# Half of the second layer's batches go from dense experts to gathered one-expert tiles at the end

**Trace summary.** How to read it: one execution, slowest core, us unless ns; L and a number is a source line. 1 busy time by engine, 2 the same in 40 slices (tenths; PEclk the granted TensorE clock), 3 DMA queues, 4 the chain that set the end, 5 groups by cost and what they waited for, 6 DMA issues and landing times.

```text
span 5940.0 us, 78093 instructions
## 1 busy us (share of the span) xinstructions
PE 4598.7 (77%) x18810; PEld 3470.3 (58%) x18811; DVE 2353.9 (40%) x7015; ACT 1654.3 (28%) x3984; POOL 3086.8 (52%) x3206
## 2 busy tenths in 40 slices
PE   3565565655556579999878899888988898898888
PEld 2444444444444446666567777676767676776767
DVE  5333333333333332222254444444444444344342
ACT  2444344444444322222211211111111111211212
POOL 5777777777777700000175455546555455356440
PEclk8878888787877889999989999999999999999999
DMA  5333333333333321221343233323323232233230
GB/s 177 102 102 102 102 102 102 102 100 102 101 102 102 102 67 69 76 76 70 126 134 91 76 89 89 87 78 96 88 84 88 73 89 82 64 88 98 72 77 9
DMA packets 241919, 540.12 MB, mean 91 GB/s; under 512 B 62481, under 2 KB 102555, under 8 KB 241380
## 3 DMA queue, kind: packets, MB, share of 16 engines
q0 software_dynamic: 150528, 411.24, 24.4%
q1 hardware_dynamic: 77652, 107.15, 5.4%
q10 hardware_dynamic: 13200, 14.94, 0.8%
HBM read 461.00 MB, written 72.09 MB: 90 GB/s over the span
## 4 chain that ended last, share of the span: by engine, by line
PE 58%; POOL 17%; issue 11%; DVE 6%; DVEq 4%; DMA 2%; ACT 2%; POOLq 0%; ACTq 0%; SPq 0%
POOL G L211 17%; PE bank L321 17%; PE bank L776 13%; PE bank L787 11%; PE bank L745 6%; PE bank L729 3%; PE bank L718 3%; PE bank L315 2%; DVE S L256 2%; DMA G<-table,idx_slot 2%; PE bank L676 1%; PE bank L664 1%; PE bank L751 1%; DVEq L195 1%; DVE acc L275 1%
## 5 line engine op out<-in xcount | busy, mean ns | idle before, releaser
L211 POOL DMA_INDIRECT G<-table,idx_slot x3136 | 3039.0, 969 | 1845.4 <-issue 952.5
L321 PE MATMUL bank<-G,S 128*128 128x264 f32 (+1 forms) x7040 | 2031.0, 441 | 951.4 <-DVE S L250 437.7
L321 PEld LDWEIGHTS bank<-G,S 128*128 128x128 f32 x7040 | 1461.1, 217 | 1406.5 <-issue 970.1
L776 PE MATMUL bank<-qT,wx 128*128 128x256 f32 x3200 | 816.4, 414 | 150.2 <-issue 149.7
L600 ACT ACTIVATE qh<-bank,b1e 128x256 f32<-128x256 f32 x800 | 335.1, 470 | 2020.7 <-PE bank L776 2020.7
L275 DVE TENSOR_TENSOR acc<-acc,bank 128x264 f32 (+1 forms) x880 | 374.2, 425 | 1220.9 <-PE bank L321 1132.7
L776 PEld LDWEIGHTS bank<-qT,wx 128*128 128x128 f32 x3200 | 659.6, 209 | 272.5 <-issue 166.0
L787 PE MATMUL bank<-wx,qh 128*128 128x256 f32 x3200 | 738.2, 384 | 25.8 <-issue 20.8
L256 DVE SCALAR_TENSOR_TENSOR S<-iota,rel_node,bank 128x128 f32<-128x128 f32 x1760 | 496.0, 343 | 479.3 <-PE bank L315 449.4
L787 PEld LDWEIGHTS bank<-wx,qh 128*128 128x128 f32 x3200 | 610.8, 193 | 119.3 <-issue 30.0
L231 ACT ACTIVATE G<-G,w_e 128x256 f32<-128x256 f32 x1568 | 666.6, 496 | 0.0
(11 more groups left out here) (172 smaller groups left out, 2288.9 us busy)
## 6 DMA issues: line engine op xcount, KB each, us to landing
table<-Y SPq DMA_DIRECT2D x200, 256.0 KB, 2.0
G<-table,idx_slot POOLq DMA_INDIRECT x3136, 2.8
typ_rows<-in_typ_flat SPq DMA_DIRECT2D x392, 48.0 KB
wx<-in_W ACTq DMA_DIRECT2D x16, 512.0 KB, 13.9
wx<-in_x SPq DMA_DIRECT2D x5, 1280.0 KB, 13.4
table<-acc SPq DMA_DIRECT2D x5, 1280.0 KB, 7.0
x_dram<-wx SPq DMA_DIRECT2D x25, 256.0 KB, 2.2
q<-x_dram SPq DMA_DIRECT2D x25, 256.0 KB
```

The lines of the kernel that those rows point to most:

```text
L211: pool.indirect_dma_start(G[:, k, j, 0:D], None, table[:, :], bass.IndirectOffsetOnAxis(ap=idx_slot[:, k, j:j + 1], axis=0),).then_inc(gat ...
L321: last = pe.matmul(ps[:, 0:width], S[:, slot, j, :], G[:, k, j, 0:width], start=(j == 0), stop=(j == 3))
L776: mm = pe.matmul(bank[4 + u][:, v * TOK:(v + 1) * TOK], W1e[:, e, k, f * P:(f + 1) * P], qT[:, k, :], start=(k == 0), stop=(k == KD - 1))
```

**Old kernel.**

- time, median of 3 runs: 5940.28 us (5939.06 to 5944.47)
- span of the profiled execution: 5940.0 us
- TensorE busy: 4598.7 us (77%)
- VectorE busy: 2353.9 us (40%)
- ScalarE busy: 1654.3 us (28%)
- GpSimd busy: 3086.8 us (52%)
- chain that ended last: PE 58%, POOL 17%, issue 11%, DVE 6%, DVEq 4%, DMA 2%, ACT 2%

**Task.**

```python
x = x + _L1_gnn_ref(_layernorm(x), ...)      # mean over edges by (node, type), x8 weights, relu
x = x + _L1_ffn_ref(_layernorm(x)[None], ...)

def _L1_ffn_ref(x, gate_w, gate_b, W1, b1, W2, b2):
    xf = x.reshape(-1, 256)
    probs = jax.nn.softmax(xf @ gate_w + gate_b, axis=-1)
    top2_vals, top2_idx = jax.lax.top_k(probs, 2)
    cw = jnp.zeros((N, 8)).at[jnp.arange(N)[:, None], top2_idx].add(top2_vals)
    def step(acc, params):
        w1, bb1, w2, bb2, we = params          # w1 256x512, w2 512x256
        h = jax.nn.gelu(xf @ w1 + bb1, approximate=False)
        return (acc + we[:, None] * (h @ w2 + bb2), None)
    out, _ = jax.lax.scan(step, jnp.zeros_like(xf), (W1, b1, W2, b2, cw.T))
    return out
```

**Modification.** Batches 0, 2, ..., 22 (12 of them) keep the dense experts, but over two steps instead of one: experts 0 to 3 in the odd step that follows and 4 to 7 in the even one after it. The other 13 (1, 3, ..., 23, and 24) get no dense experts. For them VectorE and TensorE work out, for each token, its rank among the tokens that chose the same expert, and add token number and gate to a list for each expert (`ranks`, `place`, `mark`, `fill_lists`, `grow_lists`). Their sums with the gated biases are stored to the output, and the normalised rows of all batches to a new DRAM tensor `q_dram`. After the last step a plan is made of 32 tiles of 256 list slots with one expert each. For each tile GpSimd gathers the rows from `q_dram`, TensorE transposes them and does the two products (`W1s` is the expert's first weight matrix, copied by VectorE; the second is picked by a register), VectorE scales by the gate, and two indirect DMAs add the rows to the output. Each adding DMA is issued when all earlier ones have landed. Small buffers are rearranged; target nodes and layer 1's row indices become 16-bit.

```diff
@@ -25,6 +25,13 @@
 KF = F // P
 GW = D + R
 EPS = 1e-5
+ND = NB // 2
+NS = NB - ND
+LIVE = (NS - 1) * TOK + N - (NB - 1) * TOK
+CAPT = 2 * -(-LIVE // TOK)
+SLOTS = CAPT * NE
+JT = (2 * LIVE + NE * (TOK - 1)) // TOK
+JU = 8
...
+            after = G1[:, :, :, :].rearrange("p k j d -> p (k j d)")
+            W1s = after[:, 0:2 * KD * F].rearrange("p (s k f) -> p s k f", s=2, k=KD)
+            xs = after[:, 2048:4096].rearrange("p (s t d) -> p s t d", s=4, t=2)
+            xsT = after[:, 4096:5120].rearrange("p (s k c) -> p s k c", s=2, k=KD)
+            yo = after[:, 5120:6144].rearrange("p (s t d) -> p s t d", s=2, t=2)
...
-        def steps(eng, step, weights_in=lambda: None):
-            step(0, experts=False)
+        def steps(eng, first, odd, even, weights_in=lambda: None):
+            first()
             weights_in()
-            with eng.Fori(1, NB) as b:
-                step(b)
-            step(NB, sums=False)
+            with eng.Fori(0, ND) as i:
+                odd(i, i * 2 + 1)
+                even(i, i * 2 + 2)
...
+            pool.wait_ge(s["q_out"], 16 * NB)
+            pool.wait_ge(s["o_out"], 16 * NB)
+            def gather_rows(u, t):
+                pool.indirect_dma_start(
+                    xs[:, u % 4, t, :], None, q_dram[:, :],
+                    bass.IndirectOffsetOnAxis(ap=tile_idx[:, u % JU, t:t + 1], axis=0),
+                ).then_inc(xs_in[u % 4], 16)
+            def add_rows(u, t):
+                pool.indirect_dma_start(
+                    out[:, :], bass.IndirectOffsetOnAxis(ap=tile_idx[:, u, t:t + 1], axis=0),
+                    yo[:, u % 2, t, :], None, compute_op=ALU.add,
+                ).then_inc(s["added_out"], 16)
+            def tiles(m, first=False, last=False):
+                for u in range(JU):
+                    pool.wait_ge(s["yo_ready"], m * JU + (u + 3)).then_inc(s["pool_passed"], 1)
+                    for t in range(2):
+                        if not (first and u == 0 and t == 0):
+                            pool.wait_ge(s["added_out"], m * (32 * JU) + (32 * u + 16 * t)).then_inc(s["pool_passed"], 1)
+                        add_rows(u, t)
+                        if not last or u + 3 < JU:
+                            if t == 0:
+                                pool.wait_ge(s["tile_idx_in"], m * JU + (u + 4)).then_inc(s["pool_passed"], 1)
+                            gather_rows(u + 3, t)
+            for u in range(3):
+                pool.wait_ge(s["tile_idx_in"], u + 1)
+                for t in range(2):
+                    gather_rows(u, t)
+            tiles(0, first=True)
+            with pool.Fori(1, JT // JU - 1) as m:
+                tiles(m)
+            tiles(JT // JU - 1, last=True)
...
+            def odd(i, b):
                 turns_of_step(sp, b, turn)
+                sp.wait_ge(s["q_out"], b * 16)
                 load_x2(b)
...
+            def store_q(b):
+                act.wait_ge(s["q_ready"], b + 1)
+                act.dma_start(tiles_of(q_dram)[:, bass.ds(b * 2, 2), :], q[:, :, :]).then_inc(s["q_out"], 16)
...
-                    return lambda: hidden(b - 1, e)
-                early = {0: [h(0), h(1)], 2: [h(2)], 5: [h(3)], 7: [h(4)]}
-                late = {0: [h(5)], 3: [h(6)]}
...
-            steps(act, step)
+                    return lambda: hidden(i, e)
+                turns_of_step(act, b, lambda t, units: act_turn(act, 1, t, units),
+                              {0: [h(0), h(1)], 5: [h(2)]}, {1: [h(3)]})
+                hidden(i, 4)
+                spread(b)
+                transposed(b, 1)
+                store_q(b)
+                exps(b)
+            def even(i, b):
+                def h(e):
+                    return lambda: hidden(i, e)
+                turns_of_step(act, b, lambda t, units: act_turn(act, 1, t, units),
+                              {0: [h(5)], 4: [lambda: store_routed(i, i * 2 + 1)], 6: [h(6)]}, {3: [h(7)]})
...
+            def first_product(m, u):
+                e = act.value_load(plan_i[0:1, 0, bass.ds(m * JU + u, 1)], min_val=0, max_val=NE - 1)
+                act.wait_ge(s["xsT_ps"], m * JU + (u + 1))
+                nc.scalar.copy(xsT[:, u % 2, :, :].rearrange("p k t -> p (k t)"), bank[6 + u % 2][:, :]
+                               ).then_inc(s["xsT_sb"], 1)
+                for h in range(2):
+                    act.wait_ge(s["p1_ps"], m * (2 * JU) + (2 * u + h + 1))
+                    for v in range(2):
+                        f = 2 * h + v
+                        gelu = nc.scalar.activation(qh[:, u % 2, f, :], bank[2 * (u % 2) + h][:, v * TOK:(v + 1) * TOK],
+                                                    ACT.Gelu, bias=b1e[:, bass.ds(e, 1), f:f + 1].rearrange("p a f -> p (a f)"))
+                    gelu.then_inc(s["p1_sb"], 1)
+            act.wait_ge(s["plan_ready"], 1)
+            with act.Fori(0, JT // JU) as m:
+                for u in range(JU):
+                    first_product(m, u)
...
+            def ranks(n):
+                pe.wait_ge(s["picks_ready"], n + 1)
+                pe.wait_ge(s["sums_out"], n + 1)
+                pe.matmul(bank[7][:, 0:2 * NE], upper[:, :], picks[:, :, :].rearrange("p t e -> p (t e)"),
+                          start=True, stop=False)
+                pe.matmul(bank[7][:, 0:2 * NE], ones[:, :], picked[:, :, :].rearrange("p t e -> p (t e)"),
+                          start=False, stop=True).then_inc(s["rank_ps"], 1)
+            def fill_lists(n, c):
+                pe.wait_ge(s["hot_ready"], n * 4 + (c + 1))
+                pe.matmul(bank[7][:, 0:2 * SLOTS], row_hot[:, :], col_val[:, :, :].rearrange("p a c -> p (a c)"),
+                          start=(c == 0), stop=(c == 3)).then_inc(s["lists_ps"], 1)
...
-                early = {-1: [h(0)], 0: [h(1)], 1: [y(0)], 2: [lambda: transpose_gates(b - 1), h(2)],
-                         3: [lambda: gated_biases(b - 1)], 4: [y(1)], 5: [h(3)], 6: [y(2)], 7: [h(4)]}
...
-                if experts:
-                    output(b - 1, NE - 1)
-            steps(pe, step, lambda: pe.wait_ge(s["experts_in"], 16 * 2 * NE))
+                    return lambda: output(i, e)
+                turns_of_step(pe, b, lambda t, units: pe_turn(pe, 1, t, units),
+                              {-1: [h(0)], 0: [h(1)], 1: [y(0)], 2: [lambda: transpose_gates(i * 2, 0)],
+                               3: [lambda: gated_biases(i * 2)], 5: [h(2)], 7: [y(1)]},
+                              {1: [h(3)], 4: [y(2)]})
+                hidden(i, 4)
+                transpose_q(b)
+                logit_products(b, 1)
+                output(i, 3)
+            def even(i, b):
+                def h(e):
+                    return lambda: hidden(i, e)
+                def y(e):
+                    return lambda: output(i, e)
+                def l(c):
+                    return lambda: fill_lists(i, c)
+                turns_of_step(pe, b, lambda t, units: pe_turn(pe, 1, t, units),
+                              {0: [h(5)], 1: [y(4)], 2: [lambda: transpose_gates(i * 2 + 1, 1)],
+                               3: [lambda: gated_biases(i * 2 + 1)], 5: [lambda: ranks(i)], 6: [l(0), h(6)], 7: [l(1)]},
+                              {-1: [l(2)], 1: [l(3), y(5)], 3: [h(7)]})
+                output(i, 6)
+                transpose_q(b)
+                logit_products(b, 0)
+                output(i, 7)
+            steps(pe, first, odd, even, lambda: pe.wait_ge(s["experts_in"], 16 * 2 * NE))
+            transpose_gates(NB - 1, 1)
+            gated_biases(NB - 1)
+            ranks(NS - 1)
+            for c in range(4):
+                fill_lists(NS - 1, c)
+                if c == 0:
+                    pe.matmul(bank[4][:, 0:NE], ones[:, :], picked[:, 0, :], start=True, stop=True
+                              ).then_inc(s["total_ps"], 1)
+            pe.wait_ge(s["plan_ready"], 1)
+            def transpose_tile(m, u):
+                pe.wait_ge(xs_in[u % 4], m * (8 * JU) + (32 * (u // 4) + 32))
+                transposes(bank[6 + u % 2], xs[:, u % 4, :, :], s["xsT_ps"])
+            def first_product(m, u):
+                pe.wait_ge(s["W1s_in"], m * JU + (u + 1))
+                pe.wait_ge(s["xsT_sb"], m * JU + (u + 1))
+                for h in range(2):
+                    for v in range(2):
+                        f = 2 * h + v
+                        for k in range(KD):
+                            mm = pe.matmul(bank[2 * (u % 2) + h][:, v * TOK:(v + 1) * TOK],
+                                           W1s[:, u % 2, k, f * P:(f + 1) * P], xsT[:, u % 2, k, :],
+                                           start=(k == 0), stop=(k == KD - 1))
+                    mm.then_inc(s["p1_ps"], 1)
+            def second_product(m, u):
+                e = pe.value_load(plan_i[0:1, 0, bass.ds(m * JU + u, 1)], min_val=0, max_val=NE - 1)
+                pe.wait_ge(s["p1_sb"], m * (2 * JU) + (2 * u + 2))
+                pe.wait_ge(s["yo_ready"], m * JU + (u + 1))
```

(216 more changed lines are left out.)

206 lines of the change are left out of this document (120 added, 86 removed).

**Predicted.** TensorE was taken to bound layer 1's steps, down to the pace of GpSimd's gathers once expert work went. 5940 - 620 (steps) - 70 (last experts) + 60 (lists, plan) + 335 (tiles) = 5645 us; predicted 5640, range 5510 to 5790.

**After the run.** Change in run time: +0.41%.

| | before | after |
|---|---|---|
| time, median | 5940.4 us (6 runs) | 5962.88 us (6 runs, 5956.64 to 5978.16) |
| ratio | | 1.0041, 95% interval 1.003 to 1.0053 |
| span of the profiled execution | 5940.0 us | 5961.0 us |
| layer 1's 24 steps, first to last square root | 2828.1 us | 2509.2 us |
| from the last square root to the end | 73 us | 416 us |

The kernel became 0.4% slower. The steps with the removed expert pieces became 319 us shorter, the end 343 us longer.

What follows compares the result with a forecast made beforehand.

Steps and rivals of the forecast that it cites:

- a gain of 620 us in the steps: Layer 1's steps: removing about four expert pieces from each step makes them 22% shorter, 620 us over the layer.
- a loss of 325 us at the end: After the last step: 60 us and 335 us of new work replace the last batch's 70 us of dense experts.
- 60 us for lists and plan: At the end: gates, lists and plan as a serial chain of small VectorE steps, estimated at 60 us.
- 335 us for 32 tiles: At the end: 32 tiles at 10.5 us each, 335 us.
- The step that failed: Layer 1's steps: TensorE falls from 879 to 665 us, gathers need 713, so 1000 us of steps become 780.
- the gathers (713): Layer 1's steps: the stretch's 553 gathers at 1.29 us each need at least 713 us on GpSimd.
- the hand-over between the two: Layer 1's steps: TensorE (665) and gathers (713), nearly equal limits, don't overlap fully, so 780 us was taken.
- The 10.5 us of the forecast: One tile at the end: TensorE some 10 us, two serial adds 7.5 us or more; 10.5 us taken.
- The forecast's own other side: Steps and end: waits between groups leave 280 us saved, 7 us adds cost 470 us: 6130 us; slower given 0.06.
- the 70: At the end: the last batch's dense experts, 70 us, go away.

**Why the prediction was wrong.**

**The outcome.** The change took 96 expert pieces (one dense expert on one batch each), half of all in layer 1's steps, out of steps in which they mostly filled time that TensorE spends waiting for VectorE, and put 32 tiles at the end, where nothing else runs. The steps gained 319 us (2828.1 to 2509.2 us for the 24 steps, from the first batch's normalisation to the last's), the end lost 343 us (73 to 416 us); together with 3 us at the start of layer 1 that makes the 21 us by which the profiled execution became longer. The forecast was 5640 us, from a gain of 620 us in the steps and a loss of 325 us at the end.

**What held.** TensorE was the fullest engine of the steps before, 88% busy, and the gathers did not set the pace; they do not afterwards either: in the changed kernel GpSimd still waits 552 us for free buffers, 876 before. The end was forecast as 60 us for lists and plan and 335 us for 32 tiles, 395 us in all; it took 416. The first add was issued 59 us after the last square root (5545.0 to 5603.8), and 63 more followed, 5.6 us apart in the mean, 11.2 us a tile instead of 10.5. That the tile came out near is partly luck, as the part on the end shows.

**The step that failed.** The forecast took the expert time out of TensorE's busy time in full (879 to 665 us in 1000), held the gathers (713) for the other limit, and allowed some for the hand-over between the two: 1000 us of steps were to become 780. That left TensorE's idle time about as it was, 115 instead of 121, and put the waits for VectorE that the expert pieces had covered at nothing. The 1000 us became 887 (2828.1 to 2509.2 us in all): 319 us gained instead of 620. The parts are these. TensorE's busy time fell by 528 us, not by the 605 us of the forecast. Its idle time rose by 206 us, from 330 to 536.

**Where the idle time came from.** In each group of edges VectorE compares types, makes one-hots and adds the sums, and TensorE needs the first two; at each turn and each step VectorE also loads tile numbers, normalises and reads logits. While TensorE had an expert piece between the groups, VectorE was mostly done when TensorE came for its results. Without the piece TensorE comes too early: its waits for one-hots grew from 104 to 186 us, for the comparison of types from 36 to 151 us, for the normalised rows from 5 to 47 us. Two runs show that these waits are the path. With VectorE's comparison of types issued twice VectorE worked 177 us more, and the steps of the changed kernel grew by 158 us; in the kernel before, 180 us more of the same work cost 43 us. A third agrees: with the lists and tiles left out the steps took 2457.6 us, and with the 96 remaining expert pieces left out too 2087.8, 370 us less, though TensorE's busy time fell by 646. VectorE's load does not show this: it is busy for 1237 of the 2505 us, and waits in its turn 179 us for TensorE's products ahead of the one-hots and 196 us for the group sums. It is the chain of the two, handing each group back and forth, that sets the pace.

**Where the busy time went.** The pieces removed had 745 us, half of 787 + 702. Expert time fell by 676 only, because the pieces that stayed became slower, and the group sums, the same 3376 matmuls, went from 869 to 917 us. (These times overlap a little and do not add up to the 528 exactly.) Both ran at a lower granted clock: 0.94 of 2.4 GHz in the mean over the steps before, 0.89 after, 0.79 without any expert. In one step of the changed kernel the clock was at 1.2 GHz (0.50) in two windows of 10 and 7 us at its end and the start of the next, where TensorE waited 3.5 and 4.9 us for VectorE's results, at 2.4 GHz (1.00) in the 41 us behind them, and at 0.50 again for 5 us behind a wait of 2.5 us at the start of a turn. So a wait is paid twice, as a wait and in the matmuls behind it. The doubled comparison shows the second payment by itself: with the same TensorE work, TensorE's busy time in the changed kernel's steps rose by 46 us, and the clock fell from 0.89 to 0.87. The Trainium skill ("TensorE: Matmul & The Clock Gate", section "HAM oscillation — how this bites in real kernels") describes this for a kernel that waits for a DMA between bursts of matmuls, each of which then starts cold. The traces of the tiles agree, 0.87 as they were and 0.97 when the gathers came earlier; that a wait for VectorE does the same is what the steps show. The matmuls that fill the lists added 50 us to TensorE's busy time.

**A cause that was ruled out.** With the list work left out (and no tiles at the end) the steps took 2457.6 us: the lists cost 52 us, a sixth of the missing 300. Without that work the 96 removed pieces gave back 370 us, 3.9 us each of the 7.8 us that one keeps TensorE busy. That is the main cause and the term that was mis-sized: a removed piece was worth half of its busy time.

**The end.** The balance: 96 pieces at half price gave back 370 us and the last batch's end 73, 443 in all; the lists took 52 us, the way to the first add 59, the adds of the 32 tiles 352, and 5 were left behind the last add, 468 in all. A tile's two adding DMAs run one behind the other, each 3.8 us from the start of its issue (1.6 us of it on GpSimd) to its landing, with 0.8 us more to the next issue, and GpSimd's next gather stood behind them in its order, while TensorE wanted that gather's rows before the second product of the tile in hand. That loop, from an add over a gather and TensorE back to an add, took 22.6 us for two tiles. With the gathers issued ahead of the adds a tile took 9.5 instead of 11.2 us, and the kernel 5911.72 us, 0.5% less than before the change. In the tiles' stretch, some 50 us shorter, TensorE's idle time fell by about 20 us (83 to 62) and its busy time, for the same tiles at a higher clock, by about 30 (269 to 240). The forecast took an add as 0.95 us of issue and then a gather's landing of 2.8 us, 3.75 us, and two of them as 7.5. But a landing is counted from the start of the issue, so a gather's price was 2.8 us, an add's is 3.8, and with the way to the next issue 4.6, 9.2 us for two. The 10.5 us of the forecast were 7.5 with an allowance; the loop was not in it.

**The forecast's own other side.** The strongest way to a slower kernel was told as waits between groups that keep the steps long, with 280 us saved. Its half on the steps is what happened, with 319 us. Its half on the end, 470 us from adds of 7 us, did not: the end lost 343, and an add took 3.8 us to its landing, 5.6 us to the next. (64 adds of 7 us and the 60 us for lists and plan, less the 70, give 438 us, not 470.) It was given too small a chance: that TensorE was busy 88% of the time was read as if the other 12% were a fixed cost. Of those 330 us 139 were waits for VectorE's one-hots and comparisons, 131 in number and none above 3.0 us, in hindsight a sign that VectorE was close behind; what they would grow to could not be read from them.

**What to carry to other kernels.**

Work that an in-order engine does between its waits also covers those waits: before taking it out, follow the chain of hand-overs with the partner engine through one round without that work, and do not take the busy time that goes for the gain. Here half of it came back, with the partner engine busy only half of the time. Doubling one of the partner's instructions in the kernel as it stands, and again in a version with the filler removed, tells what of its time is on the path. Work that is moved to the end runs alone, with nothing beside it to hide its hand-overs and landings, so it has to be cheaper than what the removal gives back: here than half of the busy time that it replaces, not merely than all of it.

**What the runs showed of the hardware.**

An indirect DMA that adds 128 rows of 1 KB to DRAM kept GpSimd for 1.59 us and landed 3.8 us after the start of its issue (median of 64), against 0.95 to 1.0 us and 2.8 us for an indirect gather of the same size. After a landing it took another 0.8 us until the next add was issued. TensorE's mean granted clock over the steps of one and the same group work was 0.94, 0.89 and 0.79 of 2.4 GHz with eight, four and no experts in a step (the last without the lists too), and the untouched matmuls of the group sums took 402, 419 and 451 ns in the mean.
